# Four-layer graph network: split aggregation from the fifth batch, and the second norm's sums folded through weights

## What was changed

The ring of adjacency slots shrinks from eight to six, which frees memory for `adjp` and `xkp`, the high and low parts of a batch's adjacency and rows. From batch 4 on the aggregation is three split passes; ScalarE writes the high parts, GpSimd the low part of the adjacency, VectorE that of the rows. The adjacency is loaded two batches ahead, before the stores of the batch behind. The loop keeps three iterations unrolled at each end rather than one. After the loop, VectorE multiplies each group's sums by weights that GpSimd has made meanwhile, and two reductions replace most of the arithmetic that stood behind the last group. The filler ahead of the sums' pass goes from 30 to 16 and that behind it from 70 to 28.

```diff
-        WSLOTS = 8
+        WSLOTS = 10
         EARLY = 4
+        PLAIN = 4
         RING = B - WSLOTS
...
-            iteration(0, 0, True, False)
-            with eng.Fori(0, (B - 2) // 2) as i:
...
+            for t in range(PLAIN - 1):
+                iteration(t, t % 2, t == 0, False)
+            with eng.Fori(0, (B - PLAIN - 2) // 2) as i:
...
+        def splits_ahead(t):
+            return not (isinstance(t, int) and not PLAIN <= t + 2 < B)
...
# SyncE, iteration t
+                if splits_ahead(t):
+                    sp.wait_ge(s_adj, 16 * (t + 1))
+                    load_adj(t + 2)
                if not first:
                    store_x2(t - 1)
                    store_wh(t - 1)
...
# GpSimd, iteration t: after the root, ahead of x1_low
+            def adj_low(b):
+                for c in range(C):
+                    pool.wait_ge(s_adh, C * (b - PLAIN) + c + 1)
+                    pool.tensor_tensor(adjp[1][:, c, :], adj[:, adj_slot(b), c, :], adjp[0][:, c, :].bitcast(F32),
+                                       ALU.subtract).then_inc(s_adl, 1)
...
# GpSimd, ahead of the sums' pass
+            root_of_variance(C, s_ps, VAR1)
             pool.wait_ge(s_V, 1)
             pool.wait_ge(s_ps, 4)
...
-            root_of_variance(C, s_ps, VAR1)
+            sum_weights()      # 35 small operations
...
# ScalarE, iteration t
+            def adj_high(b):
+                act.wait_ge(s_agg, b)
+                act.wait_ge(s_adj, 16 * b)
+                for c in range(C):
+                    act.copy(adjp[0][:, c, :], adj[:, adj_slot(b), c, :]).then_inc(s_adh, 1)
+            def xk_high(b):
+                act.wait_ge(s_x, 16 * (b + 1))
+                act.copy(xkp[0][:], xk[:]).then_inc(s_xkh, 1)
...
# VectorE, iteration t
+                if splits_ahead(t):
+                    dve.wait_ge(s_xkh, t + 2 - PLAIN + 1)
+                    dve.tensor_tensor(xkp[1][:], xk[:], xkp[0][:].bitcast(F32), ALU.subtract).then_inc(s_xkl, 1)
...
# VectorE, the sums of a group of four batches
-                dve.tensor_copy(turned[:, :, g * GROUP:(g + 1) * GROUP, :].rearrange("p c b q -> p c (b q)"),
-                                tok(bank[GBANK[g]])[:, :, 0:GROUP * Q]).then_inc(s_R, 1)
+                dve.tensor_tensor(sums1[:, :, rows, 0:3], found[:, :, :, 0:3], weight1[:, :, rows],
+                                  ALU.mult).then_inc(s_R, 1)
+                dve.tensor_tensor(sums2[:, :, rows, 0:5], found, weight2[:, :, rows], ALU.mult).then_inc(s_R, 1)
...
# VectorE, behind the last group: 28 operations become two
+            for k, parts_ in enumerate((sums1, sums2)):
+                s2.did(dve.tensor_reduce(xsum[:, k], parts_.rearrange("p c b q -> p c (b q)"), AX.X, ALU.add))
...
# TensorE
+                if not (isinstance(b, int) and b < PLAIN):
+                    pe.wait_ge(s_xkl, b - PLAIN + 1)
+                    for c in range(C):
+                        pe.wait_ge(s_adl, C * (b - PLAIN) + c + 1)
+                        ins = mm3(bank[4][:], [x[:, c, :] for x in xkp], [a[:, c, :] for a in adjp], c == 0, c == C - 1)
...
-            keep_awake(bank[4], 30)
+            keep_awake(bank[4], 16)
...
-            keep_awake(bank[2], 70)
+            keep_awake(bank[2], 28)
```

More of the change, by code:

```diff
@@ L153, in build @@
             ATp = pair("AT", [P, C, N])
+            msgp = pair("msg", [P, C, D])
+            xkp = pair("xk", [P, C, D])
             with ExitStack() as last_tmp:
-                msgp = [last_tmp.enter_context(nc.sbuf_tensor(f"msg_{n}", [P, C, D], F32R)) for n in ("hi", "lo")]
+                adjp = [last_tmp.enter_context(nc.sbuf_tensor(f"adj_{n}", [P, C, N], F32R)) for n in ("hi", "lo")]
             values = tmp.enter_context(nc.sbuf_tensor("values", [P, B * C * 4 * 5 + P], F32R))
-        WSLOTS = 8
+        WSLOTS = 10
         EARLY = 4
+        PLAIN = 4
         RING = B - WSLOTS
@@ L178, in build @@
         lower = sb("lower", [P, B, 3])
-        turned = sb("turned", [P, C, B, 5])
+        weight2 = sb("weight2", [P, C, B, 5])
         sgn = sb("sgn", [P, C])
@@ L182, in build @@
         rs1 = sb("rs1", [P, C])
-        dead = sb("dead", [P, C])
         xsum = sb("xsum", [P, 2, C])
@@ L302, in build @@
         s_mh = sem("s_mh")
+        s_adh = sem("s_adh")
+        s_adl = sem("s_adl")
+        s_xkh = sem("s_xkh")
+        s_xkl = sem("s_xkl")
         s_adj2 = sem("s_adj2")
@@ L366, in build @@
         VAR1 = 17
-        VAR2 = 31 + 5
+        VAR2 = 5 + 5
         LB = 2 + 2 * 2
@@ L381, in iterations @@
         def iterations(eng, iteration):
-            iteration(0, 0, True, False)
-            with eng.Fori(0, (B - 2) // 2) as i:
-                iteration(i * 2 + 1, 1, False, False)
-                iteration(i * 2 + 2, 0, False, False)
-            iteration(B - 1, 1, False, True)
+            for t in range(PLAIN - 1):
+                iteration(t, t % 2, t == 0, False)
+            with eng.Fori(0, (B - PLAIN - 2) // 2) as i:
+                iteration(i * 2 + PLAIN - 1, 1, False, False)
+                iteration(i * 2 + PLAIN, 0, False, False)
+            for t in range(B - 3, B):
+                iteration(t, t % 2, False, t == B - 1)
+        def splits_ahead(t):
+            return not (isinstance(t, int) and not PLAIN <= t + 2 < B)
         s_ET = sem("s_ET")
@@ L408, in build @@
         s_R = sem("s_R")
+        s_W = sem("s_W")
         s_m = sem("s_m")
@@ L486, in above, with per_token, per_c, per_b @@
             return ATp[b % 2][:, c, :]
+        def per_token(t, n):
+            return t[:, 0:C * B * n].rearrange("p (c b q) -> p c b q", c=C, q=n)
+        weight1 = per_token(xT, 3)
+        sums1 = per_token(tzT, 4)
+        sums2 = per_token(ghT, 6)
+        W_STEPS = 29
+        def per_c(t, n):
+            return t.rearrange("p (c a) -> p c a", a=1).broadcast_to((P, C, n))
+        def per_b(t, k):
+            return t[:, :, k].rearrange("p (a b) -> p a b", a=1).broadcast_to((P, C, B))
         group_rows = [yk[:].rearrange("p c d -> p (c d)"), trT[:, :]]
@@ L536, in raw @@
             first = at < 12 * D
-            slot = B - 3 if first else B - 2
+            slot = WSLOTS if first else B - 2
             at = at if first else at - 12 * D
@@ L609, in sp_iteration @@
                     sp.wait_ge(s_split, N_SPLIT)
+                if isinstance(t, int) and 1 <= t < PLAIN - 1:
+                    sp.wait_ge(s_adj, 16 * t)
+                    load_adj(t + 1)
+                if splits_ahead(t):
+                    sp.wait_ge(s_adj, 16 * (t + 1))
+                    load_adj(t + 2)
                 if not first:
-                    if not last:
-                        sp.wait_ge(s_adj, 16 * t)
-                        load_adj(t + 1)
                     store_x2(t - 1)
@@ L746, in iteration @@
                     root(1, t + 1, na)
+                if splits_ahead(t):
+                    adj_low(t + 2)
+                if not last:
                     x1_low(t + 1, 1 - p)
@@ L760, in _, with root_of_variance @@
             pool.memset(values[:].bitcast(F32), 0.0).then_inc(s_V, 1)
+            def root_of_variance(t, after, steps):
+                pool.wait_ge(after, steps)
+                pool.tensor_tensor(lr[:, 0:t], lv[:, 0:t], power[:, 0:t], ALU.pow).then_inc(s_pw, 1)
+            root_of_variance(C, s_ps, VAR1)
             pool.wait_ge(s_V, 1)
@@ L771, in _, with sum_weights @@
                     pool.tensor_tensor(lo, of_group(k, g), hi.bitcast(F32), ALU.subtract).then_inc(s_Vlo, 1)
-            def root_of_variance(t, after, steps):
-                pool.wait_ge(after, steps)
-                pool.tensor_tensor(lr[:, 0:t], lv[:, 0:t], power[:, 0:t], ALU.pow).then_inc(s_pw, 1)
-            root_of_variance(C, s_ps, VAR1)
+            def sum_weights():
+                share = 0.5 / BN
+                pool.wait_ge(s_m, 7)
+                tt = tt1[:].rearrange("p b c -> p c b")
+                low = [xT[:, (3 + k) * C * B:(4 + k) * C * B].rearrange("p (c b) -> p c b", b=B) for k in range(5)]
+                more = [nT[:, k * C * B:(k + 1) * C * B].rearrange("p (c b) -> p c b", b=B) for k in range(4)]
+                small = [nT[:, 4 * C * B + k * C:4 * C * B + (k + 1) * C] for k in range(8)]
+                shifted = dj
+                s1_1, s1_2, g0, s1_q, sg1, sgq, k1, k2 = small
+                w = Steps(pool, s_W, 0, W_STEPS)
+                w.did(pool.tensor_scalar(s1_1, s1[:], share, None, ALU.mult))
+                w.did(pool.tensor_scalar(s1_2, s1[:], 2 * share, None, ALU.mult))
+                w.did(pool.tensor_scalar(g0, sgn[:], -N / 2.0, float(N), ALU.mult, ALU.add))
+                w.did(pool.tensor_scalar(k1, kept[:], 2 * N * share, None, ALU.mult))
+                w.did(pool.tensor_tensor(shifted[:], tt, per_c(kept[:], B), ALU.subtract))
+                w.did(pool.tensor_scalar(low[0], tt, share, None, ALU.mult))
```

(78 more changed lines are left out.)

## The computation

```python
# layer 0
aggregated = jnp.einsum('bnm,bmd->bnd', adj, x)
h = jax.nn.relu(((1.0 + eps) * x + aggregated) @ W1 + b1) @ W2 + b2
...
# layer 2: _bn takes mean and variance over batch and column, for each row i
Wh = jnp.einsum('bnf,of->bno', h, W)
att = (Wh @ a1)[:, :, None] + (Wh @ a2)[:, None, :]
att = _bn(att, g1, b1)
att = jnp.where(att >= 0, att, ALPHA * att)
att = _bn(att, g2, b2)
att = jax.nn.softmax(att, axis=2) * adj
h_prime = jnp.einsum('bij,bjo->bio', att, Wh)
```

## Baseline

| | |
|---|---|
| time, median of 3 | 814.98 us (813.48 to 816.75) |
| profiled execution, its time | 814.09 us |
| profiled execution, its span | 812.3 us |
| mean granted clock of TensorE | 0.994 of full speed |
| busy: TensorE, VectorE, ScalarE, GpSimd | 97%, 78%, 57%, 51% |
| ScalarE busy, 605 to 620 us (third pass) | 14.77 of 15 us |
| share of TensorE in the chain that ended last | 87% |
| three split passes of the convolution, 128x256 | 122.9 + 117.1 + 117.0 us busy |
| plain aggregation, 112 + 16 matmul instructions | 50.3 + 7.5 us busy |

### Its profile

How to read it: one execution, slowest core, us unless ns; L and a number is a source line. 1 busy time by engine, 2 the same in 40 slices (tenths; PEclk the granted TensorE clock), 3 DMA queues, 4 the chain that set the end, 5 groups by cost and what they waited for, 6 DMA issues and landing times.

```text
span 812.3 us, 15812 instructions
## 1 busy us (share of the span) xinstructions
PE 787.5 (97%) x4741; PEld 633.5 (78%) x4741; DVE 631.3 (78%) x1882; ACT 459.3 (57%) x907; POOL 410.6 (51%) x470
## 2 busy tenths in 40 slices
PE   8899999999999999999999998999999999999995
PEld 7788888888788788788788787878877667666662
DVE  5668768769769769769769767597799999578995
ACT  1354454454454454554554544166899997478883
POOL 0445345345335335336336335301777777269996
PEclk9999999999999999999999999999999999999998
DMA  8021230230230230230230200073234334234422
GB/s 260 27 77 32 74 104 27 76 103 26 77 103 23 80 103 19 84 103 14 90 103 13 90 26 27 15 256 145 98 113 108 94 108 142 84 112 130 143 79 65
DMA packets 50865, 70.19 MB, mean 86 GB/s; under 512 B 3792, under 2 KB 22032, under 8 KB 50704
## 3 DMA queue, kind: packets, MB, share of 16 engines
q1 hardware_dynamic: 50400, 69.65, 26.6%
q10 hardware_dynamic: 432, 0.15, 0.2%
HBM read 52.98 MB, written 16.81 MB: 86 GB/s over the span
## 4 chain that ended last, share of the span: by engine, by line
PE 87%; issue 4%; DVE 4%; POOL 3%; ACT 1%; DMA 1%; POOLq 0%; SPq 0%; DVEq 0%; ACTq 0%
PE bank L1687 29%; PE bank L1691 11%; PE bank L1692 11%; PE bank L1693 11%; PE wide L1687 6%; PE bank L1955 3%; PE wide L1693 2%; PE wide L1691 2%; PE wide L1692 2%; PE bank L1697 2%; PE bank L1968 2%; PE wide L1697 2%; PE wide L1968 1%; PE wide L1802 1%; POOL AT_lo L729 1%
## 5 line engine op out<-in xcount | busy, mean ns | idle before, releaser
L1691 PE MATMUL bank<-c_hi,conv_hi 128*128 128x256 f32 x416 | 122.9, 295 | 1.2 <-POOL c_lo L723 1.2
L1693 PE MATMUL bank<-c_hi,conv_lo 128*128 128x256 f32 x416 | 117.1, 281 | 0.0
L1692 PE MATMUL bank<-c_lo,conv_hi 128*128 128x256 f32 x416 | 117.0, 281 | 0.0
L729 POOL TENSOR_TENSOR AT_lo<-AT,AT_hi 128x512 fp32r<-128x512 f32 x64 | 82.0, 1303 | 66.6 <-ACT AT_hi L868 66.6
L1691 PEld LDWEIGHTS bank<-c_hi,conv_hi 128*128 128x128 f32 x416 | 78.6, 189 | 8.3 <-issue 7.3
L1692 PEld LDWEIGHTS bank<-c_lo,conv_hi 128*128 128x128 f32 x416 | 78.6, 189 | 0.7
L1693 PEld LDWEIGHTS bank<-c_hi,conv_lo 128*128 128x128 f32 x416 | 78.6, 189 | 0.0
L790 POOL TENSOR_SCALAR zT<-AT,c,d 128x512 f32<-128x512 f32 x62 | 56.0, 908 | 24.3 <-PE bank L1955 14.5
L1288 DVE SCALAR_TENSOR_TENSOR nT<-trT,ghT 128x512 f32<-128x512 f32 x16 | 11.1, 693 | 71.1 <-ACT trT L923 71.1
L712 POOL TENSOR_TENSOR x_lo<-x1T,x_hi 128x512 fp32r<-128x512 f32 x16 | 22.1, 1381 | 78.8 <-ACT x1T L864 78.8
L1687 PE MATMUL bank<-adj,xk 128*128 (+1 forms) x128 | 57.9, 593 | 1.3 <-DMA adj<-adj_t 1.3
(11 more groups left out here) (372 smaller groups left out, 2277.0 us busy)
## 6 DMA issues: line engine op xcount, KB each, us to landing
adj<-adj_t SPq DMA_DIRECT2D x23, 1024.0 KB, 7.0
xk<-x_tok SPq DMA_DIRECT2D x16, 256.0 KB, 3.0
xT<-x_fm SPq DMA_DIRECT2D x16, 256.0 KB, 3.1
x_dram<-c1w SPq DMA_DIRECT2D x16, 256.0 KB, 2.1
wh_dram<-whk SPq DMA_DIRECT2D x16, 256.0 KB, 2.1
ebc<-ei_dram SPq DMA_DIRECT2D x16, 256.0 KB, 3.5
whk<-wh_dram SPq DMA_DIRECT2D x16, 256.0 KB, 2.6
hp_dram<-nT SPq DMA_DIRECT2D x16, 256.0 KB, 2.0
```

Source lines behind the costliest of these rows:

```text
L729: pool.tensor_tensor(ATp[1][:, c, :], AT[:, c, :], ATp[0][:, c, :].bitcast(F32), ALU.subtract).then_inc(s_al, 1)
L1691: pe.matmul(out_, w[0], x[0], start=start, stop=False)
L1692: pe.matmul(out_, w[0], x[1], start=False, stop=False)
L1693: return pe.matmul(out_, w[1], x[0], start=False, stop=stop)
```

## Measured

Slower: a run takes 3.6% more time than it did.

The changed kernel takes 843.61 us (median of 4, 840.71 to 849.57) against 815.36 us before (median of 4, the three of the table and one more, 813.48 to 816.75): 1.0356 times, 95% interval 1.0321 to 1.0391. It is slower by 28 us, where 807 us was forecast. The execution profiled after took 849.57 us, the longest of its four, so its own rows add up to a little more than the medians.

What follows compares the result with a forecast made beforehand. TensorE, busy 97% of the span, was taken to bound the kernel where the change acts. 815 - 8 (split passes) - 2 (fillers ahead of the sums) + 2 (third pass, net) = 807 us, range 798 to 812.

Steps and rivals of the forecast that it cites:

- The step that failed first: Loop batches: added copies and subtractions fit ScalarE, GpSimd and VectorE, busy 57%, 51% and 78%, mostly where those engines wait.
- The strongest way to the slower side: Loop: GpSimd's subtractions delay next rows' low part 0.7 us in 12 batches; row block 3 us later; 818 us; slower 0.06.
- The largest gain: Loop aggregation: twelve split passes take 2.8 to 2.9 us instead of 3.59, saving some 8 us over 12 batches.
- the 14 fillers fewer ahead of the sums: Ahead of the second norm's sums: removing 14 filler matmuls saves at most 3.1 us, of which 2 are counted.
- The third pass was to begin about 8 us earlier: Behind the second norm's sums: 42 fillers fewer and shorter VectorE arithmetic start the third pass about 8 us earlier.
- these 8 us to be lost and 2 more: Third pass: the third row block queues behind six adjacency tiles, not four; ScalarE stands some 10 us, net 2 us lost.

## Review

### Why the prediction was wrong

The main cause: GpSimd's four new subtractions per batch run in the very microseconds in which VectorE normalizes the next rows (yk), and VectorE's operations wait for GpSimd's. The four normalizations take 4.8 us instead of 1.1, TensorE waits 1.6 us for them, and each of twelve batches grows from 30.6 us to 32.7 us or more, some 24 us at the least. With the subtractions left out and all else of the change kept, the kernel took 817.7 us, against 816.5 before and 843.6 after. With four such subtractions added to ten batches of the kernel before, it took 827.0 us.

- The step that failed first is that the added copies and subtractions cost nothing, because busy shares leave room and "most of that work falls where those engines wait". GpSimd was indeed idle there for 5.1 us, and its own next work, the low part of the next rows, was hardly late (1.84 us behind the transposition of yk rather than 1.79). But what its idle time was worth to VectorE was not asked. Four normalizations take 1.11 us with GpSimd idle, 4.80 us beside four subtractions that take 5.02 us, and 3.82 us beside four that take 4.04 us: each waits for one. The Trainium skill, page "SBUF — State Buffer", section "SBUF: two separate sides", says that the two engines share a pair of ports: between a GpSimd instruction and one of VectorE that uses the pair, whichever starts first holds it for its whole instruction, and the other blocks. The durations agree with that; that the ports are the reason, no run here isolates. The trace of the kernel before had shown the price already, at another place of the batch:

```profile
220.53 1.51 POOL L707 TENSOR_TENSOR xk<-xk,row 128x512 f32<-128x512 f32 x1
220.93 1.66 DVE L1122 TENSOR_TENSOR h_lo<-c1w,h_hi 128x512 fp32r<-128x512 f32 x1
```

  The same subtraction of VectorE (h_lo) takes 0.69 us at 38.35, where GpSimd is idle.
- The strongest way to the slower side was put down to the low part of the next rows coming 0.7 us late on GpSimd, with 818 us. GpSimd was the right engine, but the delay came through VectorE and was three times as large: 2.0 us a batch rather than 0.7.
- Behind that wait the granted clock fell in 5 of the 12 batches of the profiled execution. In the one shown here TensorE stood 1.63 us, and some 2 us later the windows of 2 us read:

```profile
347.46 0.66 PE L1756 MATMUL bank<-ident,yk 128*128 128x128 f32 x4 [1.63 <-DVE yk L101]
...
348.00:350.00 2.00, 2.00 (x9) 1.57 (x8) 1.21 (x3) 1.66 (x3) 0.69 (x1) 0.78 0.57 217
350.00:352.00 2.00, 2.00 (x6) 1.56 (x5) 0.00 (x0) 0.00 (x0) 0.59 (x1) 0.50 0.01 3
352.00:354.00 2.00, 2.00 (x9) 1.58 (x8) 0.49 (x1) 1.28 (x2) 0.00 (x0) 0.86 0.00 0
```

  A clock of 0.50 is 1.2 GHz instead of 2.4. Such a batch takes 34.2 us instead of 32.65. The sum for the loop is 12 times 2.0, plus 5 times 1.6, plus 1.3 in the last batch, which has a clock of 0.94: 33 of the 34.2 us. Why the clock fell in these batches and not in the other seven, with the same wait, isn't shown. This part was not forecast at all.
- The largest gain was to come from the twelve split passes, 0.65 to 0.7 us per batch, some 8 us, nearly all on the path. The duration was right (2.77 us against 3.43, 0.66 less), the path was not. The gain is zero. With the plain passes put back into the changed kernel it took 842.2 us, as long as with the split ones. A busy share of TensorE near 100% was read as proof that TensorE set the pace; it only showed that the aggregation just filled the time until GpSimd and VectorE had made the next operands (c_lo and F_), the last of them 6.1 us behind the first convolution in either kernel.
- For the 14 fillers fewer ahead of the sums 2 us were counted; 0.5 us came out (33.2 us from the store of the row terms to the sums' end before, 32.7 after). VectorE made its first mask 2.6 us earlier, counted from that store (2.1 us behind it rather than 4.7). But arithmetic for the leaky part, moved behind that mask, took 1.2 us of it, and gaps of 0.4 and 0.8 us opened in its next masks, waits for TensorE at 569.36 and 571.55. The granted clock was 0.50 from 568 to 570 us and 0.75 from 570 to 572. In the trace of a kernel that differs only behind the sums' end (there the third row block is loaded ahead of the six adjacency tiles) the clock was 1.00, the gaps are missing, and VectorE's first reduction of the sums starts 31.3 us after that store rather than 32.9 (its first operation behind the sums started after 33.2 before): at full clock some 2 us are there. The lower clock stands in three of the four traces with 16 fillers and in neither of the two with 30; whether the fillers decide it wasn't tried.
- The third pass was to begin about 8 us earlier behind the sums, and these 8 us to be lost and 2 more. The net came out: it began 8.4 us earlier, and the second product left 2.0 us later. The way to it was only partly right. ScalarE stood 6.6 us for the third row block where 10 were reckoned: it wanted the block 14.0 us after the adjacency loads began, not 12.4, and the block landed after 20.6, not 22.5 (which is short of half as much again: 15.5 and 7.7 are 23.2). So the block was used only 0.4 us later than before (20.6 us rather than 20.2). Most of the rest came behind it: TensorE stood 3.9 us for ScalarE until 618.71, the granted clock was 0.50 from 619 to 625 us, and ScalarE waited for the maximum that follows TensorE's transpositions:

```profile
626.90 0.69 ACT L1111 ACTIVATE PT<-bank,nmax 128x512 f32<-128x512 f32 x1 [1.53 <-DVE nmax L1583]
```

  That the total still is 2 us is luck. With the block's load put ahead of the six tiles the kernel took 836.2 us, the clock stayed at 1.00 there, and the stretch from the sums' end to the second product's store fell by 5.2 us.

### What to carry to other kernels

Before work is put into GpSimd's idle time, look at what VectorE does in those microseconds; short operations of VectorE from SBUF to SBUF on the path can each wait for a whole GpSimd instruction, as here (1.30 us instead of 0.34). A TensorE that is always busy isn't proof that a shorter matmul pays: measure the distance between two events that other engines set, and see whether the work between them is only filling. When a buffer ring shrinks, count what is loaded again later, and what stands behind it in the same queue.

### What the runs showed that was not expected

Not every operation of VectorE waits beside GpSimd. The other normalization of the batch, x2k, has the same line and size but reads PSUM. In the changed kernel it stands beside a subtraction of GpSimd, in the kernel before, in the third row, beside none:

```profile
236.34 1.36 DVE L101 TENSOR_SCALAR x2k<-wide,nb_mv,nb_y 128x128 f32<-128x128 f32 x4
236.55 1.29 POOL L764 TENSOR_TENSOR AT_lo<-AT,AT_hi 128x512 fp32r<-128x512 f32 x1 [2.49 <-ACT AT_hi L969]
...
532.25 1.36 DVE L101 TENSOR_SCALAR x2k<-wide,nb_mv,nb_y 128x128 f32<-128x128 f32 x4
```

Its four take 1.36 us either way, where those of yk, from SBUF to SBUF, went from 1.11 to 4.80 us. And with a wait of 1.6 us per batch the time scatters: identical loop code lasted until 538.51 us in one profiled execution and until 529.35 us in that of the kernel with the third row block's load put first, whose mean granted clock was 0.994 instead of 0.972; four executions of the changed kernel spread over 9 us, where the four before spread over 3.3 us and the ten with the subtractions left out over 4.4 us.
